# Softmax of the first attention: one exponential per head, and a mask prepared on GpSimd

**Profile.** The page is one execution under the profiler, slowest core; times in us unless marked ns, Lnnn a source line. Parts: engine busy times, 40 slices in busy tenths (PEclk is TensorE's granted clock), DMA queues, the critical chain, the costliest instruction groups (busy, mean ns, idle before and its releaser), DMA issues.

```text
span 1728.1 us, 23483 instructions
## 1 busy us (share of the span) xinstructions
PE 1459.1 (84%) x7931; PEld 1105.5 (64%) x7932; DVE 1146.8 (66%) x2348; ACT 752.1 (44%) x1172; POOL 385.8 (22%) x255
## 2 busy tenths in 40 slices
PE   6788877999997789877997999998997976888555
PEld 6676756888876688765443555565665864778523
DVE  4688867655666598622665657657545656899786
ACT  2222224222222344421986886876882103322284
POOL 1244435322221355410010000000000000545302
PEclk9999988999999899988898899999998998999876
DMA  7421201000000200040000000000000010000001
GB/s 239 147 74 51 51 28 70 1 1 0 0 0 1 72 1 0 0 176 0 1 1 1 1 1 1 1 1 1 1 1 1 1 53 1 1 0 0 1 0 49
DMA packets 33380, 44.47 MB, mean 26 GB/s; under 512 B 11779, under 2 KB 29317, under 8 KB 30742
## 3 DMA queue, kind: packets, MB, share of 16 engines
q1 hardware_dynamic: 33302, 43.44, 7.5%
HBM read 41.34 MB, written 2.10 MB: 25 GB/s over the span
## 4 chain that ended last, share of the span: by engine, by line
PE 42%; issue 23%; DVE 21%; POOL 5%; ACT 5%; DMA 1%; DVEq 1%; POOLq 1%; SPq 0%; ACTq 0%
PE psum L272 7%; PE psum L273 6%; PE psum L274 6%; PE psum L1643 5%; PE psum L1692 4%; PE psum L1622 3%; POOL f_h_lo L1202 3%; DVE a_sm L734 2%; DVE a_sc L715 2%; PE psum L486 2%; PE psum L478 1%; PE psum L628 1%; POOL a_sc L839 1%; PE psum L1632 1%; PE psum L646 1%
## 5 line engine op out<-in xcount | busy, mean ns | idle before, releaser
L1740 ACT ACTIVATE a_ring<-a_fT,a_txt 128x512 f32<-128x512 f32 x306 | 194.1, 712 | 2.9 <-PE psum L1643 2.8
L1923 DVE TENSOR_SCALAR a_ring<-a_fT,a_txt 128x512 f32<-128x512 f32 x310 | 129.2, 483 | 94.0 <-PE psum L1643 93.7
L1643 PE MATMUL psum<-a_ring,a_wide 128*32 128x512 f32 x1232 | 155.0, 607 | 7.9 <-ACT a_ring L1740 4.4
L1733 ACT ACTIVATE a_ring<-a_ring 128x2048 f32<-128x2048 f32 (+1 forms) x80 | 147.2, 1854 | 30.4 <-DVE a_ring L1923 30.1
L784 ACT ACTIVATE a_pT<-psum 128x512 fp32r<-128x512 f32 (+1 forms) x144 | 65.7, 490 | 214.1 <-PE psum L628 213.9
L834 POOL TENSOR_TENSOR a_pr<-a_pr,a_rs 128x1232 f32<-128x1232 f32 x48 | 108.0, 2250 | 167.1 <-DVE a_rs L738 167.1
L1789 POOL TENSOR_TENSOR rstd<-ve,mhalf 128x4 f32<-128x4 f32 x12 | 12.8, 1069 | 561.8 <-DVE ve L1878 561.8
L839 POOL TENSOR_TENSOR a_sc<-a_sc,a_mx 128x1232 f32<-128x1232 f32 x48 | 108.7, 2265 | 63.1 <-DVE a_mx L718 55.8
L272 PE MATMUL psum<-a_A,a_lnT 128*128 (+2 forms) x288 | 117.3, 407 | 4.9 <-DVE a_lnT_lo L729 4.8
L1692 PE MATMUL psum<-f_wd,m_h 128*128 128x256 f32 x512 | 121.0, 379 | 0.3 <-DVE x L2003 0.2
L272 PE MATMUL psum<-a_VO,a_pT 128*128 (+1 forms) x320 | 94.5, 295 | 30.4 <-DVE a_pT_lo L682 29.8
(11 more groups left out here) (316 smaller groups left out, 3669.5 us busy)
## 6 DMA issues: line engine op xcount, KB each, us to landing
a_fs<-in_fside SPq DMA_DIRECT2D x8, 1232.0 KB, 6.3
a_mk<-in_mask SPq DMA_DIRECT2D x4, 616.0 KB, 9.0
a_wk<-in_a_Wk SPq DMA_DIRECT2D x2, 1024.0 KB, 4.9
a_wv<-in_a_Wv SPq DMA_DIRECT2D x2, 1024.0 KB, 6.8
a_wqT<-in_a_WqT SPq DMA_DIRECT2D x2, 1024.0 KB, 9.3
a_wo<-in_a_Wo SPq DMA_DIRECT2D x2, 1024.0 KB, 10.6
x<-in_x SPq DMA_DIRECT2D x2, 1024.0 KB, 13.9
f_wg<-in_f_wg SPq DMA_DIRECT2D x1, 2048.0 KB, 8.3
```

The lines of the kernel that those rows point to most:

```text
L1643: ins = eng.matmul(bank(RHO)[32 * q:32 * q + 32], wide[:, e, 31 - r:63 - r], ring[i % RING][:, q, :], start=k == 0, stop=r == last and e = ...
L1733: eng.activation(to[:, 0:len(ts), :], to[:, 0:len(ts), :], ACT.Tanh).then_inc(tanh_done, 1)
L1740: ins = eng.activation(to[:, q, :], fT[c % 2][:, e, :], ACT.Tanh, bias=txt[:, e, col:col + 1])
L1923: ins = eng.tensor_scalar(ring[i % RING][:, q, :], fT[c % 2][:, e, :], txt[:, e, col:col + 1], None, ALU.add)
```

**Old kernel.**

- time, median of 3: 1728.82 us (1728.63 to 1731.14)
- the profiled execution: 1729.87 us, span 1728.1 us
- TensorE busy: 1459.1 us, 84% of the span
- VectorE busy: 1146.8 us, 66%
- ScalarE busy: 752.1 us, 44%
- GpSimd busy: 385.8 us, 22%
- first attention, 200 to 240 us of the span: TensorE, VectorE, ScalarE, GpSimd busy: 34.61, 33.54, 9.89, 17.70 us of 40

**Task.**

```python
q = (queries @ Wq + bq)...; k = (keys @ Wk + bk)...; v = (values @ Wv + bv)...
att = einsum('bhqd,bhkd->bhqk', q, k) / sqrt(D_K)
att = att * attention_weights
att = where(attention_mask, -inf, att)
att = softmax(att, axis=-1)
out = einsum('bhqk,bhkd->bhqd', att, v)
x = x + out @ Wo + bo
```

**Patch.** For the first attention only:

- The folded scale is negated, so the scores come negated; GpSimd turns the u8 mask of a tile into f32, times the negated mask value, and VectorE adds it with a plain add and takes the minimum in place of the maximum.
- GpSimd's subtraction of the maximum is gone. ScalarE does 16 exponentials of 77 columns with scale -1 and the minimum as bias, and each gives its sum along. They stand in three lots between ScalarE's other work.
- VectorE's sum over the exponentials is gone, and its reciprocal stands after the minimum, not before the last group of scores.
- GpSimd's loop over the tiles is unrolled.

```diff
-        self.scale = float(self.hd) ** -0.5
+        self.scale = float(self.hd) ** -0.5 * (-1.0 if fside else 1.0)
...
+            if L.fside:
+                mf = [M(n + f"mf{i}", [P, HK]) for i in range(2)]
...
                             if L.fside:
-                                eng.wait_ge(s["masks_loaded"], 16 * (T // CT + 1))
-                                eng.scalar_tensor_tensor(out=v, in0=of_tile(mk, T, 0, H, CT), scalar=L.mask_value, in1=v,
-                                                         op0=ALU.mult, op1=ALU.add).then_inc(s["sc_steps"], 1)
+                                eng.wait_ge(s["mask_made"], T + 1)
+                                eng.tensor_tensor(sc[i][:], sc[i][:], mf[i][:], ALU.add).then_inc(s["sc_steps"], 1)
                                 eng.wait_ge(s["sc_steps"], SC0 + NSC * T + 1)
-                            eng.tensor_reduce(mx[:, i, :], v, AX, ALU.max).then_inc(s["sc_steps"], 1)
+                            eng.tensor_reduce(mx[:, i, :], v, AX, ALU.min if L.fside else ALU.max).then_inc(s["sc_steps"], 1)
...
-                    if live(t, 4, NT):
+                    if not L.fside and live(t, 4, NT):
                         T, i = t - 4, u
                         eng.wait_ge(s["exp_done"], T0 + T + 1)
                         eng.tensor_reduce(sm[:, i, :], pr[i][:, 0:HK].rearrange("p (h k) -> p h k", k=S2), AX, ALU.add).then_inc(s["sum_steps"], 1)
...
                     low(2)
                     of_scores(2)
+                    if L.fside and live(t, 4, NT):
+                        T, i = t - 4, u
+                        eng.wait_ge(s["exp_done"], T0 + T + 1)
+                        if has_before(T, 2):
+                            eng.wait_ge(s["probs_done"], T0 + T - 1)
+                        eng.reciprocal(rs[:, i, :], sm[:, i, :]).then_inc(s["sum_steps"], 2)
...
+                    def exps(heads):
+                        if not L.fside or not live(t, 2, NT):
+                            return
+                        T, i = t - 2, u
+                        if heads[0] == 0:
+                            eng.wait_ge(s["sc_steps"], SC0 + NSC * (T + 1))
+                            if has_before(T, 2):
+                                eng.wait_ge(s["pT_ready"], 3 * (T0 + T - 1))
+                        for k in heads:
+                            at = slice(k * S2, (k + 1) * S2)
+                            ins = eng.activation(pr[i][:, at], sc[i][:, at], ACT.Exp, bias=mx[:, i, k:k + 1], scale=-1.0, accum_out=sm[:, i, k:k + 1])
+                        if heads[-1] == H - 1:
+                            ins.then_inc(s["exp_done"], 1)
+
                     take_scores(0)
                     take_pT(0)
+                    exps(range(0, 5))
                     take_pT(1)
+                    exps(range(5, 10))
                     take_scores(1)
...
+                    exps(range(10, H))
...
                 def body(t, u):
+                    if L.fside and live(t, 2, NT):
+                        T, i = t - 2, u
+                        eng.wait_ge(s["masks_loaded"], 16 * (T // CT + 1))
+                        if has_before(T, 2):
+                            eng.wait_ge(s["sc_steps"], SC0 + NSC * (T - 1))
+                        eng.tensor_scalar(mf[i][:].rearrange("p (h k) -> p h k", k=S2), of_tile(mk, T, 0, H, CT), -L.mask_value, 1.0, ALU.mult, ALU.mult).then_inc(s["mask_made"], 1)
...
-                    if live(t, 3, NT):
+                    if not L.fside and live(t, 3, NT):
                         T, i = t - 3, 1 - u
                         v = sc[i][:].rearrange("p (h k) -> p h k", k=S2)
                         eng.wait_ge(s["sc_steps"], SC0 + NSC * (T + 1))
...
-                pipeline(eng, NT, 6, 2, body)
+                pipeline(eng, NT, NT if L.fside else 6, 2, body)
```

More of the change, by code:

```diff
@@ L61, in pipeline @@
         body(t, t % step)
[L62 to L65, removed]
+    if n > lead:
+        with eng.Fori(0, (n - lead) // step) as i:
+            for u in range(step):
+                body(i * step + (lead + u), (lead + u) % step)
+    for t in range(n, n + min(lead, 6)):
         body(t, t % step)
@@ L305, in build @@
         )}
-        attention_tiles = {"tiles": 0, "sc_steps": 0, "split": 0}
+        attention_tiles = {"tiles": 0, "sc_steps": 0, "split": 0, "shifted": 0}
         def attention(L):
@@ L363, in attention @@
                     s["masks_loaded"] = sem(n + "masks_loaded")
+                    s["mask_made"] = sem(n + "mask_made")
                 else:
@@ L369, in attention @@
             LO0 = attention_tiles["split"]
-            T0, SC0 = attention_tiles["tiles"], attention_tiles["sc_steps"]
+            T0, SC0, SH0 = attention_tiles["tiles"], attention_tiles["sc_steps"], attention_tiles["shifted"]
             if L.fside:
@@ L807, in body @@
                         eng.activation(lnT[i][:].rearrange("p a n -> p (a n)"), bank(7, 0, KT * P), ACT.Copy).then_inc(s["lnT_taken"], 1)
-                    if live(t, 2, NT):
+                    exps(range(10, H))
+                    if not L.fside and live(t, 2, NT):
                         T, i = t - 2, u
-                        eng.wait_ge(s["shifted"], T0 + T + 1)
+                        eng.wait_ge(s["shifted"], SH0 + T + 1)
                         if has_before(T, 2):
@@ L845, in body @@
                         eng.tensor_tensor(rstd[:, i:i + 1], ve[:, i:i + 1], mhalf[:, 0:1], ALU.pow).then_inc(s["ln_rstd"], 1)
-                pipeline(eng, NT, 6, 2, body)
+                pipeline(eng, NT, NT if L.fside else 6, 2, body)
             parts["gpsimd"].append(pool_main)
             attention_tiles["tiles"] += NT
+            attention_tiles["shifted"] += 0 if L.fside else NT
             attention_tiles["split"] += NT if L.split_out else 0
```

**After the run.** New time over old: 1.0049, so close to no change.

The changed kernel takes 1739.09 us (median of 4 runs, 1737.99 to 1739.54) against 1729.98 us for the kernel before in the same comparison: ratio 1.0049, 95% interval 1.0034 to 1.0064, some 9 us slower. The profiled execution took 1739.3 us with a span of 1737.5 us, 9.4 us over the span before; all but 0.2 us of that lies ahead of the end of the first attention (the first statistics step of the next layer, with which the stage ends, starts at 263.79 us, in the kernel before at 254.58 us).

A forecast was written before the change was run, and what follows sets the result against it. The prediction took a once-a-tile loop through the late reciprocal to bound the first attention: terms of 13.2 us, so 13.0 to 13.3 a tile against 11.4 to 11.6, some 1.6 us on about 15 tiles, +24 us: 1752 us, between 1736 and 1768.

The forecast's parts named there:

- the ring: First attention: reciprocal, normalisation, transposes, scores, layernorm transposes to factor multiply, mask add and extremum close once a tile, 13.2 us.
- the term of 5.0 us: First attention, from the layernorm transposes to the factor multiply (218.47 to 223.46 us): 5.0 us of each tile's loop.
- seven terms: Reciprocal 0.25, normalisation 2.25, transposes and second scores 2.3, layernorm transposes to multiply 5.0, multiply 0.48, mask add 1.5, extremum 1.44 us.
- way to the other side: TensorE keeps pace, the 5.0 us stretch shrinks to about 3, loop 11 us, kernel near 1720 us; faster: chance 0.1.
- The forecast of 13 us a tile: First attention of the changed kernel: 13.0 to 13.3 us a tile, from a 13.2 us loop and estimated handovers.
- the tile of before, 11.4 to 11.6 us: First attention of the kernel before: time per tile, from mask steps at 201.25 and, two tiles later, 223.98 us.
- the sum of 15 tiles at 1.6 us: First attention: some 1.6 us more a tile on about 15 tiles, giving +24 us.
- VectorE alone set the pace before: First attention of the kernel before: VectorE sets the pace, its mask step recurring at 11.4 us a tile.
- ScalarE has room: First attention: sixteen small exponentials replace one on ScalarE, which was said to have room; no time was charged.

**Why the prediction was right in direction and wrong in size.**

The prediction was 1752 us in a range of 1736 to 1768, slower by some 24 us; measured were 1739.09 us, slower by 9 us. The kernel got slower as forecast, within the range, but by well under half of what was forecast.

**Main cause.** The change does free VectorE, but puts two waits in its way, and each alone keeps a tile near the 12.06 us that it took before, or above it, so that the freed time buys nothing; the end of the stage then got 5.0 us longer, the largest part of the 9 us. One wait is the reciprocal behind the minimum: the normalisation on GpSimd, the transposes on TensorE and with them the next tile's scores wait for it. The other is sixteen exponentials of 0.34 us start to start, 5.5 us a tile, where one took 1.2 us: the reciprocal cannot come earlier than they end. With the late reciprocal and one exponential a tile took 11.5 to 11.7 us in rounds at a granted clock of 1.00 and about 13.1 in the others (0.87); with the early reciprocal and sixteen exponentials it took 11.8 to 11.9 in the middle of the stage, with both waits 11.92. The four combinations show it:

| | reciprocal early | reciprocal behind the minimum |
|---|---|---|
| one exponential | 1689.23 us | 1743.45 us |
| sixteen exponentials | 1734.40 us | 1739.09 us (the change) |

(The upper row leaves out the bias and the sums of 15 of 16 heads.) Taking both waits away gives 40 us against the kernel before (1729.77 us), with TensorE busy 69.52 of 70 us; taking one away gives little or nothing. How much of the 40 us a kernel would keep that does every head's bias and sum, no run shows. What made the kernel slower, and not merely no faster, lies for the largest part, 5.0 of 9.2 us, at the end of the stage: from the last minimum to its end took 23.16 us against 18.18, because the last tile's exponentials stood on ScalarE behind a copy that waited, by way of the normalisation of the tile before, for that same minimum. With the reciprocal alone put back that piece fell to 17.73 us and the kernel to 1734.4 us; the 4.6 us that it still lost against the kernel before lie mostly in the 15 spacings between the tiles' minima, 176.91 us against 173.43.

**Right: the ring.** The prediction said that reciprocal, normalisation, transposes, scores, mask add and minimum would close once a tile. The trace of the changed kernel shows it link by link, and moving the reciprocal alone in the kernel before cost 26 us. There the ring took 13.65 us, about what was forecast for the changed kernel, at a granted clock of 0.87.

**Wrong: the term of 5.0 us.** The prediction added the ring up to 13.2 us from seven terms; the largest was this one, from the layernorm transposes to the factor multiply. It was read from a tile of the kernel before in which TensorE had just stood idle 2.21 us, and the granted clock in those 5 us (218.4 to 223.5) was 0.67. One round earlier, after 0.76 us of idling and at a clock of 1.00, the same stretch took 3.88 us. The timeline of the kernel before, 195 to 219 us, shows how the rounds differ:

```profile
195.13 0.44 PE L597 MATMUL psum<-ident,a_lnx 128*128 128x128 f32 x2 [2.81 <-DVE a_lnx L755]
...
195.41 3.64 PE L646 MATMUL psum<-a_VO,a_pT 128*128 x8
...
206.88 0.44 PE L597 MATMUL psum<-ident,a_lnx 128*128 128x128 f32 x2 [0.76 <-DVE a_lnx L755]
...
207.21 1.99 PE L646 MATMUL psum<-a_VO,a_pT 128*128 x8
...
210.76 0.42 DVE L707 TENSOR_TENSOR a_sc<-psum,a_fs 128x308 f32<-128x308 f32 x1
```

The product behind the transposes (L646) took 3.64 us in one round, at a granted clock of 0.66 between 195.1 and 200.1 us, and 1.99 in the next. In the changed kernel the stretch measured 3.64 us (211.99 to 215.63), at a granted clock of 1.00 of full speed, which is the 2.4 GHz level, between 120 and 190 us. So the ring closed in 11.9 us, not in 13.0 to 13.3; the 1.36 us by which this term was too long is nearly all of the difference from 13.2. The prediction's way to the other side had the stretch shrink to 3 us and the kernel end near 1720 us; it did shrink, but the kernel got no faster. The forecast of 13 us a tile does appear where ScalarE is quick: with one exponential and the late reciprocal the tile took 13.1 us in most rounds, with TensorE idle 2.43 us in one piece, score matmuls of 0.59 us instead of 0.37, and a granted clock of 0.89 over the stretch. With sixteen exponentials TensorE's idle time came in pieces of 1.5 and 0.9 us, and the clock stayed up, which hid part of the price of the late reciprocal. That the break-up is what kept the clock up goes with these traces, but was not tried by itself, and one round in four with one exponential stayed at 1.00 after an idle piece of the same length (2.35 us).

**Wrong: the tile of before, 11.4 to 11.6 us.** It came from two tiles near the end that were quicker than those in the middle, where six took 12.06 us each. With 11.92 after and 12.06 before, the steady rounds lost nothing; the sum of 15 tiles at 1.6 us had no ground. The 15 spacings together lost 2.1 us, all of it among the first four and the last three. Nor did VectorE alone set the pace before, as the prediction had it: between 120 and 190 us it was busy 58.78 us of 70.

**Left out: the ends.** The prediction had no term for the last tile, which cost 5.0 us and was the largest piece. It also had none for the way to the first minimum, which grew by 0.8 us. A further 1.3 us lies ahead of the stage's tiles, which start at 51.81 to 53.31 us in the changed kernel and the four variants run beside it, at 52.04 in the kernel before; whether the change has a part in that stays open.

**Half right: "ScalarE has room".** By busy time it had (41.35 us of the 70 between 120 and 190). In order it had not: its copy of the layernormed tile, behind ten exponentials, was what ended VectorE's wait of 2.46 us in a steady round. In the steady rounds that cost little, since the scores that VectorE needs next end shortly after: at the same clock of 1.00 a tile took 11.67 us with one exponential and 11.92 with sixteen. It cost much in the last tile, and wherever the reciprocal is early and waits for the exponentials themselves.

**The mask.** A mask made f32 bought nothing by itself: the u8 step took 1.44 us in the kernel before with the reciprocal moved, where GpSimd ran nothing beside it, and the f32 add takes 1.44 us too. The 2.7 to 3.3 us that it took in some rounds of the kernel before were the price of GpSimd's normalisation at the same time: in all 15 rounds where the two met there, the mask step ended 1.29 or 1.30 us after the normalisation, whether it had taken 1.63 or 3.26 us, and with the early reciprocal and sixteen exponentials the f32 add as well took 3.16 us, ending 1.30 us after the normalisation. The Trainium skill, "SBUF — State Buffer", section "SBUF: two separate sides", says that a VectorE instruction with two SBUF inputs and a GpSimd instruction that reads SBUF lock a shared port pair against each other for the whole instruction; the trace agrees, since 1.30 us is nearly the 1.44 us that the add takes alone.

**The price of an exponential.** An exponential of 77 columns took 0.35 us, one of 1232 columns with the same operands 1.31 us. The Trainium skill, "ScalarE: Activation LUTs", section "What ACT_TABLE_LOAD costs", gives about 280 ns plus 0.833 ns a column for an activation with a bias per partition; by that, an estimate, 344 and 1306 ns, and the trace agrees.

**What to carry to other kernels.**

When engines hand tiles to each other in order, price the ring that a moved instruction closes, at both levels of the clock that the trace shows, and price the first and last tile apart from the steady rounds. An engine with low busy time can still hold others if a short copy stands behind its new long row of instructions. And when a change takes real work away and nothing comes of it, look for two waits of the same length: undoing one shows little, undoing both shows the room.

**What the runs showed of the hardware that was not expected.**

With a quicker ScalarE the kernel got slower: one exponential a tile in place of sixteen, with the reciprocal behind the minimum, took 1743.45 us against 1739.09 us.
